# A new opening order, and the first work of layers 3 and 4 placed beside the tails of layers 2 and 3

### What is the reference?

```python
def reference(x, adj, ...):
    # layer 1 (L0): pre-norm transformer block, 8 heads of 32, with bias 0.1*adj inside the mask
    scores = q @ k.T / sqrt(32) + where(adj > 0, 0.1 * adj * adj, -inf)
    x1 = x + softmax(scores) @ v @ wo + bo
    x = x1 + gelu(ln(x1) @ w1 + b1) @ w2 + b2
    # layer 2 (L1): 8-head attention with the mask, then layernorm(h + x)
    x = ln(x + softmax(where(adj == 0, -inf, q @ k.T / sqrt(32))) @ v @ Wo + bo)
    # layer 3 (L2): one head of 256, same mask
    x = ln(x + softmax(where(adj == 0, -inf, (x @ Wq) @ (x @ Wk).T / 16)) @ (x @ Wv) @ Wo + bo)
    # layer 4 (L3): mean over the neighbours of each label 1..4, then a gated unit
    agg = concat_d(mean over n with adj[m, n] == d of x[n])
    out = relu(agg @ Wd.T + bd)
    r, z = sigmoid(out @ Wri.T + x @ Wrh.T), sigmoid(out @ Wzi.T + x @ Wzh.T)
    n = tanh(out @ Wni.T + r * (x @ Wnh.T))
    return ln((1 - z) * n + z * x)
```

### What was edited?

1. The written orders of the first two and a bit graphs (`ORDERS_OPENING`) and of the last ones of layer 2 (`ORDERS_CLOSING`) are replaced. On VectorE `noedge.0@0`, `mask.0@0` and `edge.0@0` to `edge.3@0` now come ahead of `qlo.0@0`, and of the low halves of the later weights. On the queue of SyncE the first adjacency comes ahead of the third weight, and the copies `stack0` of graph 0 come behind `storeedge.0@0` and `loadadj.0@1`. The opening now reaches to `score.3@2`.
2. The products of layer 3's weights are made behind `spread.1@31` in layer 2's block, in four spare PSUM banks, and overwrite the halves of two source weights in SBUF; their high halves are now made by ScalarE. The first graph's x is transposed behind `project.1@31` and split into halves there too. Layer 3 leaves these units out. The first graph buffer of layer 3's `query` is a buffer of its own, the second lies in the other weight halves.
3. In layer 3's block, for graph 0 of layer 4, the cast of the adjacency stands behind `copylo.3` of graph 15 on VectorE, its transposes and `map.0` behind `mix.3` of graph 15 on TensorE, `map.1` behind `turnout.1`. The halves of the features and the copy back of the adjacency are made there as well. Layers 3 and 4 share their PSUM banks. Layer 4 leaves these units out, and its four small starting operations on VectorE come behind `mask.0` of graph 0.

```diff
...
-        shift.0@0 turna.0@0 turna.1@0 shift.1@0 shift.2@0 qk.0@0 qk.1@0 shift.3@0 shift.4@0 v.0@0 shift.5@0
-        score.0@0 shift.6@0 v.1@0 score.1@0 qk.2@0 turn.0@0 score.2@0 turn.1@0 qk.3@0 score.3@0 score.4@0
...
+        shift.0@0 turna.0@0 turna.1@0 shift.1@0 shift.2@0 qk.0@0 qk.1@0 v.0@0 shift.3@0 qk.2@0 shift.4@0
+        score.0@0 shift.5@0 score.1@0 shift.6@0 score.2@0 turn.0@0 turn.1@0 qk.3@0 score.3@0 score.4@0 score.5@0
...
-        stats1.0@0 wlo.0@0 wlo.1@0 norm1.0@0 wlo.2@0 wlo.3@0 floa.0@0 floa.1@0 wlo.4@0 addshift.0@0 addshift.1@0
-        addshift.2@0 wlo.5@0 qlo.0@0 qlo.1@0 mask.0@0 noedge.0@0 wlo.6@0 stats1.0@1 edge.0@0 edge.1@0 row.0@0
-        wlo.7@0 row.1@0 edge.2@0 addshift.3@0 edge.3@0 row.2@0 norm1.0@1 row.3@0 row.4@0 row.5@0 qlo.2@0 qlo.3@0
...
+        stats1.0@0 noedge.0@0 norm1.0@0 mask.0@0 floa.0@0 wlo.0@0 floa.1@0 edge.0@0 edge.1@0 addshift.0@0
+        wlo.1@0 edge.2@0 addshift.1@0 edge.3@0 wlo.2@0 wlo.3@0 qlo.0@0 qlo.1@0 addshift.2@0 row.0@0 noedge.0@1
+        row.1@0 addshift.3@0 wlo.4@0 row.2@0 wlo.5@0 row.3@0 row.4@0 row.5@0 qlo.2@0 qlo.3@0 row.6@0 copy.2@0
...
     "sp": """
-        loadx.0@0 firstw.0@0 firstw.1@0 firstw.2@0 firstw.3@0 gains.0@0 firstw.4@0 firstw.5@0 vecs.0@0
-        loadadj.0@0 vecs.1@0 loadx.0@1 stack0.0@0 stack0.1@0 stack0.2@0 stack0.3@0 storeedge.0@0 loadadj.0@1
-        stack1.0@0 stack1.1@0 stack1.2@0 stack1.3@0 stack0.0@1 stack0.1@1 stack0.2@1 stack0.3@1 stack1.3@1
-        loadx.0@2 stack1.0@1 storeedge.0@1 loadadj.0@2 stack1.1@1 stack1.2@1
+        loadx.0@0 gains.0@0 firstw.0@0 firstw.1@0 loadadj.0@0 firstw.2@0 vecs.0@0 firstw.3@0 storeedge.0@0
+        firstw.4@0 vecs.1@0 loadadj.0@1 stack0.0@0 stack0.1@0 stack0.2@0 stack0.3@0 firstw.5@0 loadx.0@1
+        stack1.0@0 stack1.2@0 stack1.1@0 storeedge.0@1 stack1.3@0 loadx.0@2 stack0.0@1 stack0.2@1 stack0.1@1
+        stack0.3@1 loadadj.0@2 stack1.1@1 stack1.3@1 stack1.0@1 stack1.2@1 stack0.1@2 stack0.0@2 stack0.2@2
+        stack0.3@2 loadadj.0@3 store.0@0
     """,
...
@@ -510,6 +517,13 @@
         self.fresh_hi, self.fresh_lo = ph.sem("fresh_hi"), ph.sem("fresh_lo")
         self.x_loaded = Steps(ph.sems("x_loaded"), 16, 0, graphs)
         self.bias_loaded = Steps(ph.sems("bias_loaded"), 16, 0, graphs)
+
+
+        self.pairs = ((0, 1), (2, 3))
+        self.multiplied, self.folded_hi, self.folded_lo = (ph.sem(k) for k in ("multiplied", "folded_hi", "folded_lo"))
+        self.turned_x, self.feats_hi, self.feats_lo = (
+            Steps(ph.sems(k), CT, 0, graphs) for k in ("turned_x", "feats_hi", "feats_lo"))
+        self.feats = [f[:].rearrange("p j d -> p (j d)").rearrange("p (a c n) -> p a c n", a=2, n=N) for f in self.w2]
 
         self.stored = Steps(ph.sems("stored"), 16, 16, graphs)
 
...
                         turn(g, (k, i), wide, i).then_inc(spread.of(g), 1)
+                        if (i, g) == (GROUPS - 1, last):
+                            pe.wait_ge(biased, TILES * 2 * graphs)
+                            wait_copied_to(pe, TILES * 2 * graphs - 1)
+                            pe.wait_ge(shared.fresh_lo, 4)
+                            for f, (left, right) in enumerate(shared.pairs):
+                                (lh, ll), (rh, rl) = shared.halves[left], shared.halves[right]
+                                for b in range(CT):
+                                    for c in range(CT):
+                                        mm = product(pe, fold_bank[CT * f + b][:, 0:D],
+                                                     (lh[:, c, b * P:(b + 1) * P], ll[:, c, b * P:(b + 1) * P]),
+                                                     (rh[:, c], rl[:, c]), c == 0, c == CT - 1)
+                                    mm.then_inc(shared.multiplied, 1)
...
                                              weight("wo", c, 0, D), c == 0, c == CT - 1)
                         mm.then_inc(projected.of(g), 1)
+                        if (i, g) == (1, last):
+                            shared.x_loaded.wait(pe, 0, 16)
+                            pe.wait_ge(mix_raw, GROUPS * 2 * graphs)
+                            for n in range(CT):
+                                for t in range(NT):
+                                    mm = pe.transpose(turnx_bank[n][:, t * P:(t + 1) * P],
+                                                      shared.x[0][:, t, n * P:(n + 1) * P], ident[:])
+                                mm.then_inc(shared.turned_x.of(0), 1)
                     elif k == "turnb":
...
                             .then_inc(mix_hi.of(g), 1)
+                        if (i, g) == (GROUPS - 1, last):
+                            for f, (left, _) in enumerate(shared.pairs):
+                                act.wait_ge(shared.multiplied, CT * (f + 1))
+                                for b in range(CT):
+                                    act.activation(shared.halves[left][0][:, b], fold_bank[CT * f + b][:, 0:D], ACT.Copy)\
+                                        .then_inc(shared.folded_hi, 1)
+                            for n in range(CT):
+                                shared.turned_x.wait(act, 0, n + 1)
+                                act.activation(shared.feats[0][:, 0, n], turnx_bank[n], ACT.Copy)\
+                                    .then_inc(shared.feats_hi.of(0), 1)
...
+                        if (i, g) == (GROUPS - 1, last):
+                            for f, (left, _) in enumerate(shared.pairs):
+                                hi, lo = shared.halves[left]
+                                for b in range(CT):
+                                    dve.wait_ge(shared.folded_hi, CT * f + b + 1)
+                                    dve.tensor_tensor(lo[:, b], fold_bank[CT * f + b][:, 0:D], hi[:, b].bitcast(F32),
+                                                      ALU.subtract).then_inc(shared.folded_lo, 1)
...
+                        if g == last:
+                            for n in range(CT):
+                                shared.feats_hi.wait(dve, 0, n + 1)
+                                dve.tensor_tensor(shared.feats[0][:, 1, n], turnx_bank[n],
+                                                  shared.feats[0][:, 0, n].bitcast(F32), ALU.subtract)\
+                                    .then_inc(shared.feats_lo.of(0), 1)
...
 
+        self.adj_cast, self.adj_turned, self.adj_ready, self.feats_hi, self.feats_lo, self.map_done = (
+            Steps(ph.sems(k), n, 0, graphs) for k, n in (("adj_cast", 1), ("adj_turned", 2), ("adj_ready", 2),
+                                                         ("feats_hi", CT), ("feats_lo", CT), ("map_done", 2 * NT)))
...
         self.ident_b = ph.buf("ident_b", [P, P], BF16)
+        self.adj_b = [ph.buf("adj_b0", [P, NT, N], BF16)]
+        self.bank = [ctx.enter_context(nc.psum_tensor(f"late_bank{s}", [P, 4, N], F32)) for s in range(STREAMS)]
         self.adj, self.hid_in = ph.bufs("adj", [P, NT, N], I32), ph.bufs("hid_in", [P, CT, N])
...
-        folded = {k: (ph.buf(k + "h", [P, CT, D], F32R), ph.buf(k + "l", [P, CT, D], F32R)) for k in ("qk", "vo")}
+        folded = {"qk": shared.halves[0], "vo": shared.halves[2]}
...
         xres = ph.bufs("xres", [P, NT, D])
-
-        feats = [f[:].rearrange("p j d -> p (j d)").rearrange("p (a c n) -> p a c n", a=2, n=N) for f in shared.w2]
-        query = [f[:].rearrange("p c m -> p (c m)").rearrange("p (a c n) -> p a c n", a=2, n=N) for f in shared.w1]
+        feats = shared.feats
+
+        query0 = ph.buf("query0", [P, 2, CT, N], F32R)
+        query = [[[query0[:, h, c] for c in range(CT)] for h in range(2)],
+                 [[shared.halves[1 + 2 * c][h].rearrange("p c m -> p (c m)") for c in range(CT)] for h in range(2)]]
         value = ph.bufs("value", [P, 2, NT, D], F32R)
         prob = ph.bufs("prob", [P, NT, N])
         probT = ph.bufs("probT", [P, 2, NT, N], F32R)
...
                 for kind, i, late in orders[engine]:
-                    if 0 <= k - late < graphs:
+
+                    if 0 <= k - late < graphs and not (k == late and kind in ("turnx", "featshi", "featslo")):
...
-                for f, (_, left, right) in enumerate(pairs):
-                    (lh, ll), (rh, rl) = shared.halves[left], shared.halves[right]
-                    for b in range(CT):
-                        for c in range(CT):
-                            mm = product(pe, bank[f][:, 2 + b, 0:D], (lh[:, c, b * P:(b + 1) * P], ll[:, c, b * P:(b + 1) * P]),
-                                         (rh[:, c], rl[:, c]), c == 0, c == CT - 1)
-                        mm.then_inc(multiplied, 1)
+                def map_first(t):
+
+                    late.feats_hi.wait(pe, 0, CT)
+                    late.feats_lo.wait(pe, 0, CT)
+                    pe.wait_ge(late.lo, 1)
+                    hi, lo = late.split["wd"]
+                    for c in range(CT):
+                        mm = product(pe, bank[0][:, t],
```

(102 more changed lines are left out.)

189 lines of the change are left out of this document (96 added, 93 removed).

### Where does the old version spend its time?

One profiled execution on the slowest core, in us unless ns is written; L12 is line 12 of the kernel. 1 busy time (PEld: TensorE's weight loads), 2 busy tenths in 40 slices (PEclk: granted clock), 3 DMA queues, 4 the chain that ended last, 5 costly groups with the idle time before them and its releaser, 6 DMA issues. The chain is left out here.

```text
span 2988.2 us, 69338 instructions
## 1 busy us (share of the span) xinstructions
PE 2893.9 (97%) x25360; PEld 2511.5 (84%) x25360; DVE 2317.2 (78%) x5450; ACT 1872.2 (63%) x3980; POOL 407.3 (14%) x408
## 2 busy tenths in 40 slices
PE   8999999999999999999999998999979999999997
PEld 6788888888888888888888886999968888888886
DVE  7788888888888877998999897777756766767664
ACT  6677777777777778999999996454532222222221
POOL 1111111112111111000000001111101111101011
PEclk9999999999999999999999999999999999999999
DMA  6344443333444433555555552132310101011110
GB/s 180 79 115 107 108 113 93 93 93 93 101 110 117 122 84 99 132 136 135 142 133 131 152 130 80 51 99 84 109 47 29 57 29 57 29 57 44 42 36 15
DMA packets 194412, 273.64 MB, mean 92 GB/s; under 512 B 22945, under 2 KB 103457, under 8 KB 194081
## 3 DMA queue, kind: packets, MB, share of 16 engines
q1 hardware_dynamic: 194080, 269.20, 34.0%
HBM read 92.95 MB, written 41.94 MB: 45 GB/s over the span
## 5 line engine op out<-in xcount | busy, mean ns | idle before, releaser
L1171 DVE CUSTOM_DVE_ANT_0 l_prob<-l_score_bank,l_bias 128x512 f32<-128x512 f32 x1024 | 686.3, 684 | 93.4 <-PE l_turn_bank L891 39.8
L1006 ACT ACTIVATE l_prob<-l_prob,l_low 128x512 f32<-128x512 f32 x1024 | 730.7, 718 | 42.5 <-DVE l_low L1171 39.5
L891 PE MATMUL l_turn_bank<-shared_ident,l_prob 128*128 128x128 f32 x4096 | 605.0, 275 | 4.6 <-ACT l_prob L1006 2.4
L891 PEld LDWEIGHTS l_turn_bank<-shared_ident,l_prob 128*128 128x128 f32 x4096 | 479.5, 140 | 101.5 <-issue 31.7
L884 PE MATMUL l_score_bank<-l_stack 128*128 128x512 f32 x1024 | 425.4, 450 | 15.5 <-DMA l_stack<-l_parts 13.8
L1012 ACT ACTIVATE l_probT<-l_turn_bank 128x512 f32<-128x512 f32 x640 | 376.8, 592 | 85.7 <-PE l_turn_bank L891 82.3
L1179 DVE COPY l_probT<-l_turn_bank 128x512 f32<-128x512 f32 x384 | 262.3, 683 | 47.5 <-PE l_turn_bank L891 47.0
L907 PE MATMUL l_mix_bank<-l_probT,l_value 128*32 128x128 f32 x8192 | 276.8, 276 | 0.0
L907 PEld LDWEIGHTS l_mix_bank<-l_probT,l_value 128*32 128x32 f32 x8192 | 208.8, 110 | 51.4 <-issue 46.6
L1755 PE MATMUL l_bank<-l_mapped_hi,l_mask 128*128 128x258 f32 x1024 | 239.6, 284 | 11.3 <-DVE l_acc L1880 4.9
L884 PEld LDWEIGHTS l_score_bank<-l_stack 128*128 128x128 f32 x1024 | 181.1, 190 | 46.9 <-issue 18.1
(11 more groups left out here) (355 smaller groups left out, 7319.8 us busy)
## 6 DMA issues: line engine op xcount, KB each, us to landing
l_stack<-l_parts SPq DMA_DIRECT2D x1024, 128.0 KB, 2.4
l_x_sb<-x SPq DMA_DIRECT2D x32, 512.0 KB, 4.6
shared_adj<-adj SPq DMA_DIRECT2D x16, 1024.0 KB, 7.4
x<-l_xres SPq DMA_DIRECT2D x32, 512.0 KB, 3.2
late_adj<-adj SPq DMA_DIRECT2D x16, 1024.0 KB, 6.5
no_edge<-l_edge SPq DMA_DIRECT2D x16, 512.0 KB, 7.3
l_bias<-no_edge SPq DMA_DIRECT2D x16, 512.0 KB, 4.9
shared_adj<-no_edge SPq DMA_DIRECT2D x16, 512.0 KB, 4.6
```

The source lines that it names most:

```text
L891: mm = pe.transpose(turn_bank[:, n % 2, b * P:(b + 1) * P], prob[:, n % 4, b * P:(b + 1) * P], ident[:])
L1006: act.activation(prob[:, n % 4], prob[:, n % 4], ACT.Exp, bias=low[s][:, column(i):column(i) + 1], scale=-1.0, accum_out=total[s][:, colum ...
L1171: dve.tensor_tensor_reduce(prob[:, n % 4], score_bank[:, n % SCORES], edges(g)[:, q], -HEAD_SCALE, 3e38, ALU.add, ALU.min, low[s][:, colum ...
```

### What were the times without the change?

| | before |
|---|---|
| median of 3 runs | 2985.71 us (2983.81 to 2987.85) |
| the profiled execution | 2990.03 us, its span 2988.2 us |
| TensorE matmul busy | 2893.9 us, 97% of the span |
| VectorE busy | 2317.2 us, 78% |
| ScalarE busy | 1872.2 us, 63% |
| GpSimd busy | 407.3 us, 14% |
| granted TensorE clock, mean | 0.990 |

### Faster or slower?

New time over old: 0.997, so close to no change.

| | changed kernel |
|---|---|
| median of 7 runs | 2975.04 us (2973.46 to 2980.77), beside 2984.45 us (2980.67 to 2987.85) for the kernel before, 7 runs |
| ratio to before | 0.997, 95% interval 0.996 to 0.998 |
| second measurement, another chip: 5 runs | 2978.93 us beside 2989.88 us, ratio 0.9961 (0.9948 to 0.9975) |
| the profiled execution | 2980.77 us, its span 2978.4 us |
| TensorE matmul busy | 2894.7 us, 97% of the span |

The change made the kernel faster by 9.4 us by the medians. TensorE's work is unchanged (2893.9 us before, 2894.7 us after), so all of the gain is waiting that has gone. The two traces of the changed kernel are of executions above its medians (2980.77 us here, 5.7 us above; 2983.77 us in the second measurement, 4.8 us above), and so is that of the kernel before (2990.03 us, 4.3 us above).

What follows compares the result with a forecast made beforehand. TensorE, busy for 97% of the span, was taken as the bound, so only its waits could go: 2985.7 - 5.3 - 6.5 - 3 = about 2971 us, range 2960 to 2982 us, chance of faster 0.86.

Steps and rivals of the forecast that it cites:

- TensorE is full, so only waits can go: Whole kernel: TensorE is busy for 97% of the span, so only its waits at the start and two layer borders can go.
- Layers 3 to 4: Start of layer 4's block: 15.07 us to first label product becomes about 7; 8 gained, 1.5 given back, net 6.5 us.
- Layers 2 to 3: Barrier before layer 3: 7.56 us of work moves ahead; subtractions return 1.29 us, the later projection about 1; net 5.3 us.
- Opening: Kernel start: vectors load sooner and edges leave the softmax rows' way, but first stack copies queue later; net gain 3 us.
- The risk that the prediction named: Opening: first stack copies queue behind edge store and next adjacency, heads start some 18 us later; then about 2992 us.
- Closing order: End of layer 2: the new closing order was counted as nothing.

### Why was the prediction right, and which of its steps were not?

**The main cause.** The gain comes from the work that was moved ahead of the two barriers, where TensorE otherwise waits. With the moved work and the old written orders the kernel took 0.9972 of the time before (0.9963 to 0.9982), 8.4 us less; with the new written orders and no moved work it took 1.0005 (0.9996 to 1.0014). Of the moved work, the cast, the transposes and two maps of layer 4 alone gave 0.998 (0.9971 to 0.9989), 6.0 us. The whole change gave 0.997 (0.996 to 0.998), from 2984.45 to 2975.04 us, where the prediction said 2971 us, in a range of 2960 to 2982 us. Below, softmax rows are the 1024 that VectorE makes in layers 1 and 2, 32 a graph, counted from 0; stages are measured between their starts.

**TensorE is full, so only waits can go: right.** Its busy time is 2893.9 us before and 2894.7 us after, and the span is 9.8 us shorter in the traces.

**Layers 3 to 4, 6.5 us: right in size, and its mechanism held.** Forecast was 8 us gained behind the barrier and 1.5 us given back by the cast. From the start of layer 4's block to the first label product the trace shows 5.8 us instead of 15.07 us, so 9.3 us were gained. The cast, 1.22 us on VectorE, stands in VectorE's last chain, as forecast: ahead of the addition that frees the bank for layer 3's last mix product. TensorE waits 1.41 us there instead of 0.67 us (the lines stand below, first before, then changed). From layer 3's last softmax row to the start of layer 4's block it took 19.08 us instead of 18.04 us, so 1.0 us was given back. A second giveback was not foreseen: the lower clock right behind the first label products, worth 30.44 - 28.93 = 1.5 us. From layer 3's last softmax row to layer 4's fifth mask the whole border went from 61.81 us to 55.06 us, 6.75 us.

```profile
2183.71 0.36 PE L465 MATMUL l_bank<-l_value,l_probT 128*128 128x256 f32 x1 [0.67 <-DVE l_xres L1594]
```

```profile
2180.10 0.36 PE L472 MATMUL late_bank<-l_value,l_probT 128*128 128x256 f32 x1 [1.41 <-DVE l_xres L1687]
```

**Layers 2 to 3, 5.3 us: the direction held, the size was too large: two of its terms were wrong, and the clock was left out.** Forecast was that 7.56 us of weight products and transposes leave the place behind the barrier, and that 1.29 us on VectorE and 1 us on TensorE are given back ahead of it. From the last softmax row of layer 2 (row 1023) to the first of layer 3 it was 38.2 us before and 34.0 us with the moved work and the old closing order; with the new closing order it was 38.3 us without the moved work and 35.5 to 35.9 us with it (35.7 us in the changed kernel). So the move is worth 4.2 us with the old closing order and some 2.6 us with the new one.

- The prediction let the weight products push the last projection back by 1 us. They pushed it by 0.1 to 0.2 us: it starts 8.1 us behind the last softmax row without them and 8.2 us with them, and 9.3 and 9.5 us with the new closing order. TensorE had waited 2.59 us at that spot for VectorE's low half of the mixed heads, and the products took 2.95 us in its place.
- It had no term for the clock in that projection. Behind the wait of 2.59 us the kernel before ran the first half of the projection's 24 products at 0.41 us each; with the weight products ahead of it each takes 0.28 us, 3.0 us instead of 4.4 us in all. In the changed kernel the closing order hides this gain, since with the new orders alone the projection took 3.0 us too. These are the first products of the kernel before, then those with the new orders alone:

```profile
1838.54 0.55 PE L465 MATMUL l_dense<-l_woh,l_hidden 128*128 128x256 f32 x1 [2.59 <-DVE l_hidden L1190]
1838.89 0.41 PE L466 MATMUL l_dense<-l_woh,l_hidden 128*128 128x256 f32 x1
```

```profile
1838.21 0.36 PE L472 MATMUL l_dense<-l_woh,l_hidden 128*128 128x256 f32 x1 [2.50 <-ACT l_hidden L1055]
1838.40 0.28 PE L473 MATMUL l_dense<-l_woh,l_hidden 128*128 128x256 f32 x1
```

- It let only the two feature subtractions delay the barrier, by 1.29 us. The barrier waits for VectorE's chain, and four more subtractions were put into that chain, the low halves of the weight products. These are VectorE's rows in the changed kernel:

```profile
1837.39 0.75 DVE L1246 TENSOR_TENSOR shared_w1l<-l_score_bank,shared_w1h 128x256 fp32r<-128x256 f32 x2
1838.40 0.42 DVE L1246 TENSOR_TENSOR shared_w1l<-l_score_bank,shared_w1h 128x256 fp32r<-128x256 f32 x1 [0.26 <-ACT shared_w1h L1092]
1838.74 0.41 DVE L1246 TENSOR_TENSOR shared_w1l<-l_turn_bank,shared_w1h 128x256 fp32r<-128x256 f32 x1
...
1848.65 0.68 DVE L1278 TENSOR_TENSOR shared_w2h<-l_turn_bank,shared_w2h 128x512 fp32r<-128x512 f32 x1
1849.25 0.68 DVE L1278 TENSOR_TENSOR shared_w2h<-l_mix_bank,shared_w2h 128x512 fp32r<-128x512 f32 x1
```

  Together they are 0.75 + 0.42 + 0.41 = 1.58 us beside the 1.3 us of the features. The stretch from the end of the last projection to the first product behind the barrier grew by 2.9 us, from 7.8 us (8.3 us with the new orders alone) to 10.7 us.
- It took the first query products at their price before. Before, the weight products behind the barrier ran at the lower clock and the query products after them at the full one. Now the query products are the first behind a wait of 9.79 us, and run at the lower clock. Windows of TensorE's first work behind the barrier (the granted clock is the third number from the end), of the kernel before at its query products and of the changed kernel at its own:

```profile
1858.00:1862.00 4.00, 3.69 (x20) 3.10 (x20) 0.90 (x2) 1.22 (x3) 1.30 (x1) 1.00 0.41 131
```

```profile
1851.00:1856.00 5.00, 4.56 (x11) 3.63 (x12) 0.69 (x1) 0.60 (x1) 1.35 (x2) 0.50 0.17 32
```

  A granted clock of 0.50 is 1.2 GHz, 1.00 is 2.4 GHz. At 0.43 us from one product to the next instead of 0.23 us, the twelve products took 4.98 us instead of 2.87 us, 2.1 us more. The Trainium skill (page TensorE: Matmul & The Clock Gate, section What's actually happening) says that the slow clock is the default and that the engine's activity lifts it; the trace agrees, with 0.50 behind the 9.79 us wait.

Put together: with the old orders the first query product starts 21.9 us behind the last softmax row instead of 27.9 us, so 6.0 us sooner (7.56 - 2.9 + 1.4 - 0.1), and the lower clock takes 2.1 us of that back. In the changed kernel the new closing order lets the last projection start 1.2 us later besides.

**Opening, 3 us: about right in size, in part by luck, as another mechanism brought it.** With the old opening order put back, the changed kernel's ratio went from 0.997 (0.9961 in a second measurement) to 0.9983, 4 to 7 us; beside the old closing order the new opening order took 2979.37 us instead of 2983.43 us (ratios 0.9966 and 0.9972), 2 to 4 us; in the traces the end of the opening (softmax row 96) comes 2.2 us sooner with the new order, 216.0 us on average over four traces against 218.2 us. Forecast were vectors that are loaded sooner and edges out of the way of the softmax rows. The earlier vectors gave nothing: the first product came at 6.54 instead of 8.64 us, but the first transpose at 13.86 instead of 13.84 us, as it waits for the first norm. The risk that the prediction named, the first stack copies behind more work in the queue, is real: softmax row 0 starts 1.6 us later, row 8 6.5 us and row 32 7.8 us later than before. What pays for it is one later wait that goes. In the kernel before TensorE stood still for 6.36 us, for a stack copy of the second graph, and then worked at the lower clock. Windows of the kernel before, the wait and what follows it:

```profile
98.60:104.90 6.30, 0.01 (x1) 0.00 (x0) 2.24 (x6) 4.16 (x10) 0.00 (x0) 0.67 0.87 208
104.90:109.00 4.10, 4.03 (x36) 2.84 (x37) 0.00 (x0) 0.00 (x0) 0.00 (x0) 0.50 0.02 8
```

With the new order the wait is gone. From softmax row 31 to row 64 the kernel before took 77.4 us, in which TensorE was idle for 7.4 us, at a mean clock of 0.93; the changed kernel takes 66.7 us with 0.9 us idle at 1.00 (first before, then changed):

```profile
73.46:150.90 77.44, 70.06 (x663) 60.15 (x656) 58.94 (x139) 54.71 (x115) 10.18 (x13) 0.93 0.33 83
80.96:147.66 66.70, 65.83 (x645) 56.87 (x644) 56.55 (x137) 53.63 (x114) 9.97 (x13) 1.00 0.32 78
```

Nearly 8 us lost in the first graph and more than 10 us won in the second leave the small gain.

**Closing order, counted as nothing: not quite.** It makes one new wait of 1.5 to 2.0 us for ScalarE's copy of a transposed tile, in all four traces that have it. It also lets the last projection start 1.2 us later, and between softmax rows 900 and 1023 TensorE was granted 0.97 to 0.99 of its clock on average, against 0.99 to 1.00 with the old order. From softmax row 900 to layer 3's first row the kernels with the moved work took 202.4 and 201.7 us with the old closing order and 206.7, 208.3 and 209.0 us with the new one, about 6 us more. The times show less: 2985.55 against 2983.43 us with the old opening order, and with the new one a gain over the kernel before of 9.4 and 10.95 us against 12.6 us with the old closing order. So the new closing order brings no gain that shows and by the medians costs 2 to 3 us; by the ratios it is between 1.5 us of gain (0.9961 against 0.9966) and 3.3 us of loss (0.9983 against 0.9972). Why the traces show more of it than the times is open. Part may be which executions were traced: the two of the changed kernel took 5.7 and 4.8 us more than its medians, the one with the old closing order 0.6 us more. The stage ahead of it, where no order differs, was also the shortest in these two traces (1439.9 and 1441.5 us against 1443.5 to 1446.3 us in the six others).

**The sum.** Forecast were 5.3 + 6.5 + 3 = 14.8 us, measured 9.4 us. The term that missed most is the first, the border of layers 2 and 3: 2.5 us in the changed kernel's trace instead of 5.3 us. It left out the lower clock behind the barrier (2.1 us) and the low halves of the weight products on VectorE (1.6 us). The closing order, counted as nothing, takes another 2 to 3 us by the medians.

### What carries over to other kernels?

Work moved ahead of a barrier is free on the engine that waits there, but not on the engine that the barrier waits for: price the halves, casts and copies that go with it on that engine's chain (here 1.6 + 1.3 us on VectorE against 0.1 to 0.2 us on TensorE). Ask what then comes first behind the barrier: here the first products ran at the lower clock behind waits of 7.8 and 9.8 us, first the weight products and, once these were moved, the query products, so that 2.1 us of the gain went back. Behind the shorter wait at the other barrier (1.4 us) the first products ran at the full clock. And compare a long kernel stage by stage at events that every version has in the same sequence, over several traces: one pair of traces showed 6.4 us in a stage where nothing was changed.

### What did the runs show of the hardware?

- TensorE's clock fell behind waits of 2 to 2.7 us in some traces and not in others. In the changed kernel a stack copy kept it waiting 2.66 us up to 1788.5, and the 7 us from 1788 were granted 0.52 on average. At layer 2's last projection the products took 0.41 us each behind a wait of 2.59 us in the kernel before, and 0.28 us behind one of 2.50 us with the new orders alone. Behind the same wait of 1.97 us eight transposes took 1.61 us in one trace of the changed kernel and 1.07 us in the other. Behind the 2.7 us wait at layer 4's first label products the clock fell to a mean of 0.94 over 30.4 us in one kernel and stayed at 1.00 in another.
- The same stretch of 804 softmax rows, with the same orders on each engine, took from 1439.90 to 1446.34 us over eight traces. In the kernel before, small waits account for some of it, 4.1 us of them for stack copies; the changed kernel had 0.5 us of those.
